# Moving layer norm to another PSUM bank, the first FFN tile's load ahead, and TensorE's transposes to the end of a slot

## What was changed

Five edits. (1) TensorE's transposes of a slot come behind its ffn and fill parts. (2) An FFN tile's first transposes go from its slot 3 to 4, its first two matmul groups from 4 and 6 to 5 and 7; the later ones stay. (3) The next row's layer-norm chunks leave bank 6 for bank 7 and their slots 10, 12, 17, 18 for 14 to 17; their statistics and normalisation are in 8 to 12. TensorE waits for bank 7 by the FFN's and layer norm's own semaphores. (4) SyncE loads all four chunks ahead of the first placing, and both halves of the tables after the chunks' transposes, ahead of the second placing of pair 1. (5) The load of a row's first FFN tile is issued when its first quarter is stored, ahead of a placing and of two more stores.

```diff
--- before.py
+++ after.py
@@ -99,7 +99,7 @@
 PT_SLOT = [8, 0, 4, 0]
 
 
-XT_SLOT, GU_SLOT, HT_SLOT, DN_SLOT = 3, (4, 6, 8, 10), (15, 16), 17
+XT_SLOT, GU_SLOT, HT_SLOT, DN_SLOT = 4, (5, 7, 8, 10), (15, 16), 17
 FFN0 = (3, 19)
 FFN0_TAIL = (0, 1, 2, 3)
 TAIL_SLOTS = DN_SLOT + 4
@@ -140,21 +140,20 @@
 
 
 LN_CHUNKS = NT // 2
-LN_STAT, LN_NORM = (7, 9, 13, 15), (8, 10, 14, 16)
-LN_SLOT = (10, 12, 17, 18)
+LN_STAT, LN_NORM = (8, 9, 10, 11), (9, 10, 11, 12)
+LN_SLOT = (14, 15, 16, 17)
 BIAS_SLOT = (10, 12, 14, 16)
 PROJ_SLOT = (25, 29, 33, SLOTS)
 
 
 BANK6 = {}
...
-    _users += [(at, 2, "ln", k) for k, at in enumerate(LN_SLOT) if _last]
...
 
 
 def seq_program(nc, x, win, wout, bqk, bv, bout, wg, wu, wd, cos, sin, ident, maskb, out):
@@ -463,13 +462,11 @@
 
         def bank6_free(eng, s, kind, k):
 
-            before, at = BANK6[(s.last, kind, k)]
+            before, at = BANK6[(kind, k)]
             if before == "pv":
                 eng.wait_ge(y_lo, NBLOCK * s.n + at + 1)
             elif before == "v":
                 eng.wait_ge(v_ok, 4 * s.n + at + 1)
-            elif before == "ln":
-                eng.wait_ge(ln_lo, LN_CHUNKS * (s.b + 1) + at + 1)
             elif before == "proj":
                 eng.wait_ge(proj_add, 4 * (s.n + 1) + at + 1)
             else:
@@ -581,33 +578,26 @@
 
             def one(s, following):
                 if s.last:
-                    sp.wait_ge(rope_mul, 4 * s.qkv(1) + 2)
-                    settle(sp)
-                    for k in range(2):
-                        ln_load((s.b + 1) % B, k)
+                    for half in range(2):
+                        sp.wait_ge(rope_mul, 4 * s.qkv(1) + 2 * half + 2)
+                        settle(sp)
+                        for k in (2 * half, 2 * half + 1):
+                            ln_load((s.b + 1) % B, k)
                 place(s.qkv(1), 1, 0)
-                if s.last:
-                    sp.wait_ge(rope_mul, 4 * s.qkv(1) + 4)
-                    settle(sp)
-                    for k in range(2, LN_CHUNKS):
-                        ln_load((s.b + 1) % B, k)
                 sp.wait_ge(qk_mm, 4 * s.qkv(1) + 4)
                 settle(sp)
                 w_in_load(0, (s.g + 1) % G)
                 if s.last:
-                    sp.wait_ge(ln_tr, LN_CHUNKS * (s.b + 1) + 2)
-                    settle(sp)
-                    table_load(0)
+                    for half in range(2):
+                        sp.wait_ge(ln_tr, LN_CHUNKS * (s.b + 1) + 2 * half + 2)
+                        settle(sp)
+                        table_load(half)
                 place(s.qkv(1), 1, 1)
                 if s.weights:
                     fw_start(2 * s.g + 1)
                 sp.wait_ge(v_mm, 4 * s.n + 4)
                 settle(sp)
                 w_v_load((s.g + 1) % G)
-                if s.last:
-                    sp.wait_ge(ln_tr, LN_CHUNKS * (s.b + 2))
-                    settle(sp)
-                    table_load(1)
                 place(s.qkv(0), 0, 0)
                 sp.wait_ge(qk_mm, 4 * s.qkv(0) + 4)
                 settle(sp)
@@ -618,13 +608,13 @@
                         ffn_load(s.b - 1, 2 * s.g + 2, 0)
                 if s.last:
                     mid_store(s, 0)
+                    sp.wait_ge(mid_out[0], 16 * (s.b + 1))
+                    settle(sp)
+                    ffn_load(s.b, 0, 0)
                 place(s.qkv(0), 0, 1)
                 if s.last:
                     for c in (1, 2):
                         mid_store(s, c)
-                    sp.wait_ge(mid_out[0], 16 * (s.b + 1))
-                    settle(sp)
-                    ffn_load(s.b, 0, 0)
                 if s.ffn:
                     ffn_store(s.b - 1, 2 * s.g + 1, 1, s.nf)
                     if not s.last:
@@ -720,8 +710,14 @@
                 if slot in V_SLOT:
                     v_piece(s, V_SLOT.index(slot))
                 if s.last and slot in LN_SLOT:
-                    bank6_free(pe, s, "ln", LN_SLOT.index(slot))
-                    ln_piece(s.b + 1, LN_SLOT.index(slot), filler)
+                    k = LN_SLOT.index(slot)
+                    if k > 0:
+                        pe.wait_ge(ln_lo, LN_CHUNKS * (s.b + 1) + k)
+                    elif s.ffn:
+                        pe.wait_ge(signals[0].up, 2 * (s.nf + 1))
+                    else:
+                        pe.wait_ge(fw_lo, FW_ROUND[2 * s.g + 1])
+                    ln_piece(s.b + 1, k, ps[:, 7, :])
 
             def proj(s, slot):
                 if slot in PROJ_SLOT:
@@ -843,6 +839,8 @@
                     if r < FW_ROUND[u + 1]:
                         if at == 0:
                             pe.wait_ge(fw_q, u + 1)
+                            if s.last and m == 1:
+                                pe.wait_ge(ln_lo, LN_CHUNKS * (s.b + 2))
                         if r > 0:
                             pe.wait_ge(fw_lo, r)
                         for j in range(4 if at == 0 else 2):
@@ -853,10 +851,12 @@
                 if s.weights:
                     fw(s, slot)
                 if s.ffn:
+                    if s.last and slot == FFN0[0] + HT_SLOT[0]:
+                        pe.wait_ge(ln_lo, LN_CHUNKS * (s.b + 2))
                     for m in range(2):
                         ffn_piece(streams[m], s.nf, slot - FFN0[m])
 
-            steps(pe, (scores, pv, transposes, ffn, fill, proj))
+            steps(pe, (scores, pv, ffn, fill, transposes, proj))
             for j in range(2):
                 for slot in range(-1, TAIL_SLOTS):
                     for k, stream in enumerate(tail):
@@ -899,7 +899,7 @@
                 if slot in V_SLOT:
                     v_part(s, V_SLOT.index(slot))
                 if s.last and slot in LN_SLOT:
-                    ln_part(s.b + 1, LN_SLOT.index(slot), filler)
+                    ln_part(s.b + 1, LN_SLOT.index(slot), ps[:, 7, :])
 
             def exp(s, u):
                 if u >= UNITS:
```

More of the change, by code:

```diff
@@ L149 @@
 BANK6 = {}
-for _last in (False, True):
-    _users = [(PV_SLOT + 4 * k, 0, "pv", k) for k in range(NBLOCK)]
-    _users += [(at, 1, "v", k) for k, at in enumerate(V_SLOT)]
-    _users += [(at, 2, "ln", k) for k, at in enumerate(LN_SLOT) if _last]
[L154 to L157, removed]
+_users = [(PV_SLOT + 4 * k, 0, "pv", k) for k in range(NBLOCK)]
+_users += [(at, 1, "v", k) for k, at in enumerate(V_SLOT)]
+_users += [(at, 2, "proj", k) for k, at in enumerate(PROJ_SLOT)]
+_users.sort()
+for _before, _user in zip([(0, 0, None, 0)] + _users, _users):
+    BANK6[_user[2:]] = _before[2:]
 def seq_program(nc, x, win, wout, bqk, bv, bout, wg, wu, wd, cos, sin, ident, maskb, out):
```

## What the kernel has to compute

```python
def _L0_attn_ref(x, W_in, b_in, W_out, b_out):
    proj = x @ W_in.T + b_in
    q, k, v = ...                      # (b, 16, 1024, 64) each
    q = _rope(q, sin, cos)
    k = _rope(k, sin, cos)
    att = jnp.einsum('bhqd,bhkd->bhqk', q, k) * scale
    att = jnp.where(mask[None, None], att, -jnp.inf)
    att = jax.nn.softmax(att, axis=-1)
    y = jnp.einsum('bhqk,bhkd->bhqd', att, v)
    return y.transpose(0, 2, 1, 3).reshape(b, t, H * VD) @ W_out.T + b_out

def _L0_ffn_ref(x, w_gate, w_up, w_down):   # H, I = 256, 704; fp4_linear quantises both operands
    gate = fp4_linear(x, w_gate)
    y = fp4_linear(x, w_up)
    return fp4_linear(jax.nn.silu(gate) * y, w_down)

x = x + _L0_attn_ref(_layernorm(x, axis=-1), ...)
x = x + _L0_ffn_ref(_layernorm(x, axis=-1), ...)
```

## The kernel as it stood

| what | value |
|---|---|
| time, median of 3 | 3769.02 us (3760.46 to 3769.07) |
| profiled execution: its time, its span | 3767.48 us, 3765.6 us |
| mean granted clock of TensorE, share of full | 0.956 |
| TensorE (PE) busy | 3138.7 us, 83% of the span |
| VectorE (DVE) busy | 2501.9 us, 66% |
| ScalarE (ACT) busy | 1932.2 us, 51% |
| GpSimd (POOL) busy | 1757.2 us, 47% |
| all transposes of the probabilities, L771 on PE | 731.4 us busy in 4612 matmuls |
| chain that ended last, by engine | PE 51%, DVE 20%, issue 11%, SyncE's queue 7%, ACT 6% |

### One profiled run, no edit

How to read it: one execution, slowest core, us unless ns; L and a number is a source line. 1 busy time by engine, 2 the same in 40 slices (tenths; PEclk the granted TensorE clock), 3 DMA queues, 4 the chain that set the end, 5 groups by cost and what they waited for, 6 DMA issues and landing times.

```text
span 3765.6 us, 75847 instructions
## 1 busy us (share of the span) xinstructions
PE 3138.7 (83%) x21873; PEld 2564.2 (68%) x21873; DVE 2501.9 (66%) x5144; ACT 1932.2 (51%) x4757; POOL 1757.2 (47%) x1951
## 2 busy tenths in 40 slices
PE   4888888888888788888888888888788888888865
PEld 3766677766777667776677767777677766777654
DVE  5666666776766666776666766666666675766667
ACT  3555555554555455555455545555455544555431
POOL 4444455444445545445345544445345444445531
PEclk8999999999999999999999999999999999999987
DMA  7333333233333343233333333233333333333320
GB/s 241 94 95 104 106 99 80 79 105 91 88 85 92 84 113 81 78 88 96 91 91 86 86 92 97 77 86 105 87 88 88 84 94 90 84 85 92 86 68 17
DMA packets 226648, 345.69 MB, mean 92 GB/s; under 512 B 56720, under 2 KB 101776, under 8 KB 226320
## 3 DMA queue, kind: packets, MB, share of 16 engines
q1 hardware_dynamic: 226320, 342.07, 33.4%
HBM read 112.21 MB, written 25.17 MB: 36 GB/s over the span
## 4 chain that ended last, share of the span: by engine, by line
PE 51%; DVE 20%; issue 11%; SPq 7%; ACT 6%; DMA 2%; POOL 2%; DVEq 1%; ACTq 0%; POOLq 0%
PE ps L788 12%; PE ps L669 8%; PE ps L671 7%; PE ps L670 7%; PE ps L771 7%; PE ps L755 4%; PE ps L756 4%; DVE nmax L1097 3%; ACT arena L938 3%; DVE rot L1063 2%; SPq L521 2%; SPq L522 2%; SPq L520 2%; DVE h L1026 2%; DVE h L1027 2%
## 5 line engine op out<-in xcount | busy, mean ns | idle before, releaser
L1281 POOL TENSOR_SCALAR arena<-arena,rinv 128x128 f32<-128x128 f32 (+7 forms) x1029 | 806.1, 783 | 1768.2 <-DVE rinv L1105 1767.5
L915 ACT ACTIVATE arena<-ps,nmax 128x128 f32<-128x128 f32 (+7 forms) x1029 | 765.6, 744 | 1268.3 <-DVE nmax L1097 1266.9
L1097 DVE TENSOR_REDUCE nmax<-ps 128x1 f32<-128x128 f32 (+7 forms) x1029 | 767.5, 746 | 545.7 <-PE ps L758 520.3
L771 PE MATMUL ps<-identf,arena 128*128 128x128 f32 x4612 | 731.4, 284 | 310.6 <-POOL arena L1281 158.8
L771 PEld LDWEIGHTS ps<-identf,arena 128*128 128x128 f32 x4612 | 498.1, 142 | 421.1 <-ACT arena L938 202.6
L938 ACT COPY arena<-ps 128x512 f32<-128x512 f32 (+3 forms) x1539 | 692.7, 483 | 107.3 <-PE ps L788 87.6
L788 PE MATMUL ps<-arena,v 128*64 128x256 f32 (+1 forms) x5120 | 562.7, 366 | 42.8 <-DVE xT L1054 31.3
L755 PE MATMUL ps<-kh,qs 128*128 128x384 f32 (+5 forms) x1541 | 563.0, 367 | 30.4 <-DMA kl<-rot 20.7
L756 PE MATMUL ps<-kl,qs 128*128 128x384 f32 (+5 forms) x1541 | 529.7, 345 | 0.0
L788 PEld LDWEIGHTS ps<-arena,v 128*64 128x64 f32 x5120 | 353.8, 138 | 207.5 <-issue 49.2
L1267 POOL TENSOR_TENSOR rot<-rot 128x512 f32<-128x512 f32 x262 | 338.4, 1292 | 51.3 <-DVE rot L1063 51.3
(11 more groups left out here) (222 smaller groups left out, 5943.5 us busy)
## 6 DMA issues: line engine op xcount, KB each, us to landing
qs<-rot SPq DMA_DIRECT2D x1040, 64.0 KB, 2.0
kh<-rot SPq DMA_DIRECT2D x1040, 64.0 KB, 2.0
kl<-rot SPq DMA_DIRECT2D x1040, 64.0 KB, 2.0
w_in<-win_split SPq DMA_DIRECT2D x65, 512.0 KB, 3.7
w_v<-wv_split SPq DMA_DIRECT2D x33, 512.0 KB, 3.3
w_out<-wout_split SPq DMA_DIRECT2D x33, 512.0 KB, 3.9
resid<-in_x SPq DMA_DIRECT2D x9, 1024.0 KB, 6.1
mid<-resid SPq DMA_DIRECT2D x32, 256.0 KB, 2.3
```

Of the source, the lines that this page charges most:

```text
L771: mm = pe.transpose(ps[:, 4 + tg % 2, j * P:(j + 1) * P], prob(u, (j0 + j) * P, P), identf[:, :])
L915: act.activation(prob(u, 0, w).rearrange("p (c k) -> p c k", k=chunk), src, ACT.Exp, bias=nmax[:, u % STATS:u % STATS + 1], scale=1.0, acc ...
L1097: dve.tensor_reduce(nmax[:, u % STATS:u % STATS + 1], ps[:, b0:b0 + w // chunk, 0:chunk], axis=AX.XY, op=ALU.max, negate=True).then_inc(ma ...
L1281: pool.tensor_scalar(pr, pr, rinv[:, u % STATS:u % STATS + 1], 1.0, ALU.mult, ALU.mult).then_inc(prob_ok, 1)
```

## Forecast, written ahead of the run

The prediction took TensorE, busy 83% of the span, as the bound. Gross 245 us less what is given back left net about 120 us: 3769 - 120 = 3650 us, 8 times in 10 between 3570 and 3735.

## Timing with the edit

The edit saved 6.3% of the run time.

The changed kernel took 3527.03 us (median of 4 runs, 3525.91 to 3531.68) against 3768.36 us for the kernel before: ratio 0.9366, 95% interval 0.935 to 0.9383, 241 us less.

The account below looks back on a forecast made before the run.

Parts of the forecast that it names:

- Transposes, put at 125 us: TensorE's transposes of the probabilities: placed last, they lose 125 of 310 us of waits; only slots with other matmuls gain.
- The tile a slot later, put at 80 us: FFN tile's first transposes: a slot more takes 80 us of the 124.2 us they wait for the quantiser.
- Layer norm, put at 40 us: Layer norm out of bank 6: frees pv and the first chunks, taking 40 of 50 us of waits.
- Given back, put at 124 us: Losses against the gross gain: tile matmuls 40 us, second placing of pair 1 24 us, chain scores, maximum, exp 60 us.
- the tile's first matmuls: FFN tile matmuls on TensorE: they follow their producers more closely, giving back 0.7 us in 58 tiles, 40 us.
- The 60 us for the chain scores, maximum, exp: Waits that come back on the chain scores, maximum, exp: 60 us given back.
- the late placing: Second placing of pair 1, behind layer norm's slot 17: VectorE needs it by slot 21; 3 us in 8 rows, 24 us.
- The other side: VectorE sets the slot, waits only change names, last steps stall 6 us or more: about 3810 us; slower by over 0.3%: 0.07.

Follow-up runs that it names:

- another run: The changed kernel with TensorE's order and the FFN tile's slots both put back, the other three edits left in: 3762.19 us, ratio 1.0032.

## Afterwards

### Why the prediction was right in its direction and wrong in its size

**The cause.** TensorE works through one queue in program order, and the change lets it stand less, by two edits. Moving the transposes of the probabilities to the end of a slot and moving the FFN tile's first transposes and matmuls one slot later took 251 us with the other edits in place; the first alone took 64 us, the second alone 132 us. Of the 235.8 us by which the profiled span fell, 194 us are idle time of TensorE and 41 us its busy time. With both put back and the other edits left in, nothing of the gain was left: the kernel took 1.0032 of the time before (1.0016 to 1.0048). The Trainium skill, "PSUM — Partial Sum Buffer", section "Engine vs sequencer instructions", says that matmuls start and complete in program order. The traces agree: with the slots alone put back, the wait for VectorE's quantiser held everything behind it, a mean of 3.5 us in 58 tiles, 204.1 us in all, though the transposes behind it had no part in it; in the 3.3 us before the tile's transposes at 1511.31 us no matmul ran.

**Transposes, put at 125 us: the step that failed.** The forecast took 310 us of waits there, for GpSimd's normalised probabilities and for ScalarE's copies, and let 125 us go, as only slots that also hold other matmuls to put ahead would gain. The waits fell by 201 us, to 108.9. The limit itself held; the size did not. Summed slot by slot in TensorE's timeline, 265 of the 310 us stood in slots that also hold FFN, q/k/v projection or layer-norm matmuls, and 51 us after the change (277 with the order alone put back); the other slots had 44 us before and 58 after. So nearly all of the wait in the slots that could gain went, and not half. The mechanism given beside it, that a copy no longer waits because the orders of TensorE and ScalarE agree, is not enough by itself: with ScalarE's copies moved ahead of its FFN part in the kernel before, so that the orders agree the other way, the wait for the copy was 173.4 us (151.3 before) and the ratio 1.0023. With TensorE's transposes moved behind its FFN part instead, it was 55.6 us. That points to TensorE's asking later in the slot; no run had it ask later with the two orders apart.

**What a wait taken away is worth.** That last run was 0.6% slower (1.0046 to 1.0079) although 159 us of waits at the transposes went. The waits next in the queue took 112 us back (the quantiser's 80, the operand split's 32), and TensorE's busy time rose by 60 us over the same instructions, at a mean granted clock of 0.938 instead of 0.956. In the changed kernel the order is worth 119 us, with the old slots only 64.

**The tile a slot later, put at 80 us.** As a wait it was right (124.2 to 42.7 us, 81.5 less). As time it was too small: alone in the kernel before, the later slots gave a ratio of 0.9744 (0.9713 to 0.9776), 96 us, and in the new order 187 us. The forecast sized each edit by its waits in the kernel before and added. TensorE's idle time indeed nearly adds: in the profiled executions the order alone took 87 us of it, the slots alone 98, both 195. What does not add is its busy time over the same 21873 matmuls: the order alone made it 27 us longer, the slots alone 22 us shorter, both 33 us shorter. Of the 168 us by which the later slots shorten the profiled span in the new order, 60 are busy time (3157.6 to 3097.4).

**Layer norm, put at 40 us.** The 50 us of waits that it was to take went, but layer norm's output is now waited for at three other places, 56 us in all where it was 0.7. With layer norm, tables and first load changed alone the kernel was 0.3% slower; beside the new slots they may give 0.6% (0.9683 against 0.9744, intervals that overlap), which stays open.

**Given back, put at 124 us.** The waits at the transposes, for the quantiser and for layer norm fell by 333 us and all of TensorE's waits by 193, so 140 us came back. That this is near 124 is luck, for it is made up otherwise: the tile's first matmuls 50 us (forecast 40), layer norm's output 56 us (not foreseen), and many small ones. The 60 us for the chain scores, maximum, exp did not show: VectorE's wait for scores fell from 520.3 to 459.0 us. VectorE's wait for the late placing grew by 22 us (9.1 to 30.9; forecast 24), but that is off TensorE's account; its 3 us a row did not follow from the two figures given, 16 us of placing and 15 us to spare, though 2.7 us a row was measured.

**What the sum left out.** TensorE's busy time fell by 41 us over the same instructions, which the forecast put at nothing. The granted clock accounts for about 35 us of that, as an estimate: (1 - 0.956) x 3765.6 us is 166 us, (1 - 0.963) x 3529.8 us is 131 us. So the span fell by 333 - 140 + 41, about 234 us (235.8 measured), where the forecast had 245 - 124 = 121. Of the difference, 76 us are the transposes and 41 us the busy time.

**The other side**, that VectorE sets the slot, did not hold: it is still idle for 992 of 3529.8 us (1264 before), and its stalls for the late placing are 2.7 us a row, not 6 or more.

### What to carry to other kernels

On an engine that works in program order, a wait that is taken away can come back at the piece that stands next, so ask which waits remain after all edits to one queue together. Then ask whether what is left still costs clock: here the idle time of two edits added, and the busy time did not. Give pieces whose inputs come late the end of the slot or the next one. An edit that gains nothing by itself may be needed for another, as by the code layer norm's move is here; that was not run.

### What the runs showed of the hardware

The granted clock is at one of its two levels (1.2 and 2.4 GHz) at a time, and it fell more often where the waits were longer. With the tile's slots put back, a matmul of 512 columns took 0.39 us before and 0.63 us from about a microsecond after an idle time of 3.44 us, and the windows over the next 5.7 us show a mean of 0.71 and 0.69; a wait of 1.82 us at the same place in another run left it at 1.00. Over the 58 tiles the clock was below 1.00 in the 5 us behind the wait 52 times in the first of these runs, where the waits had a mean of 3.5 us, and 25 times in the other, where it was 2.6 us; other waits near the tile had a part in that. Moving the transposes behind the FFN part alone raised TensorE's busy time by 60 us over the same instructions, at a mean clock of 0.938 instead of 0.956, and 54 of its 58 tiles were followed by a lower clock, against 22 in the kernel before. The Trainium skill, "TensorE: Matmul & The Clock Gate", section "HAM oscillation — how this bites in real kernels", tells of a loop whose every wait costs the clock anew; the trace with the tile's slots put back agrees for 52 of its 58 tiles.
